# Cross attention: scores and row maxima of each head on that head's 64 array rows, without zero-padded query copies

### Which function is being tuned?

```python
Q = _split_heads(q @ Wq.T + bq)
K = _split_heads(k @ Wk.T + bk)
V = _split_heads(v @ Wv.T + bv)
scores = jnp.einsum('bhnd,bhmd->bhnm', Q, K) * scale      # L3: the mask is applied here
attn = jax.nn.softmax(scores, axis=-1)
out = jnp.einsum('bhnm,bhmd->bhnd', attn, V)
...
x = x + _L0_xattn_ref(_layernorm(x), ctx_1024, ctx_1024, ...)
...
x = x + _L3_xattn_ref(_layernorm(x), ctx_1024, ctx_1024, mask_Bx1xSxS2_ik1, ...)
```

### What does the change do?

The zero-padded tiles `QM` and `QE` (one block of columns per head) become a single `QE` with one block per pair of heads. Every score matmul is split into one for each head of the pair, on 50 rows from row 0 or row 64, and each writes its own PSUM bank; the same holds for a row-maximum chunk, with 48 rows. Chunks of the two heads of a pair now alternate. In the masked layer the mask matmuls, still over all 128 rows, come after the four score matmuls of the slot. The query is loaded once, and four clearing memsets fall away.

```diff
-    h, qt, j = c // (4 * QT), c // 4 % QT, c % 4
-    p, g = h // 2, h % 2
-    return h, qt, CSTEP * j, (p // HALF) * 16 + g * 8 + (p % HALF) * QT + qt, j
+    p, qt, j, g = c // (8 * QT), c // 8 % QT, c // 2 % 4, c % 2
+    return 2 * p + g, qt, CSTEP * j, (p // HALF) * 16 + g * 8 + (p % HALF) * QT + qt, j
+
+NROW = HD * NTERM + 2
...
-        QM = [sc.sb(f"QM{u}", [P, H, S], BF16) for u in range(2)]
-        QE = [sc.sb(f"QE{u}", [P, H, S], BF16) for u in range(2)]
+        QE = [sc.sb(f"QE{u}", [P, NPAIR, S], BF16) for u in range(2)]
...
-                    for dst in (QM[u], QE[u]):
-                        d = dst[rows, :, :].rearrange("r (p g) n -> r g p n", g=2)[:, g, pairs, :]
-                        sp.dma_start(d, q_src).then_inc(kq_loaded[u][half], 16)
+                    sp.dma_start(QE[u][rows, pairs, :], q_src).then_inc(kq_loaded[u][half], 16)
...
-            for t in QM + QE:
-                nc.gpsimd.memset(t[:, :, :].rearrange("p h q -> p (h q)").bitcast(F32), 0.0).then_inc(cleared, 1)
...
                 for e in range(2):
                     pair = 2 * quad + e
-                    out = sc_ps[slot % 2][0:rows, e, :]
-                    last = nc.tensor.matmul(out, K6[s.u][:, pair, t * P:t * P + rows],
-                                            QE[s.u][:, 2 * pair:2 * pair + 2, :].rearrange("p h q -> p (h q)"),
-                                            start=True, stop=not masked)
-                    if masked:
-                        last = nc.tensor.matmul(out.rearrange("p (h q) -> p h q", h=2), R["identb"][0:rows, 0:rows],
+                    for g in range(2):
+                        part = slice(64 * g, 64 * g + NROW)
+                        last = nc.tensor.matmul(sc_ps[slot % 2][0:rows, g, e * S:(e + 1) * S],
+                                                K6[s.u][part, pair, t * P:t * P + rows], QE[s.u][part, pair, :],
+                                                start=(e == 0), stop=(e == 1 and not masked),
+                                                skip_group_check=True, tile_position=(64 * g, 0))
+                if masked:
+                    for g in range(2):
+                        out = sc_ps[slot % 2][0:rows, g, :].rearrange("p (e q) -> p e q", e=2)
+                        last = nc.tensor.matmul(out, R["identb"][0:rows, 0:rows],
                                                 MT[s.u][0:rows, t, :].unsqueeze(1).broadcast_to([rows, 2, S]),
-                                                start=False, stop=True)
+                                                start=False, stop=True, skip_group_check=True)
...
-                nc.tensor.matmul(mx_ps[c % 2][:, 0:CH], QM[1 - s.u][:, h, qt * P:(qt + 1) * P],
-                                 K6[1 - s.u][:, h // 2, at:at + CH], start=True, stop=True).then_inc(top_full, 1)
+                part = slice(64 * (h % 2), 64 * (h % 2) + HD * NTERM)
+                nc.tensor.matmul(mx_ps[c % 2][:, 0:CH], QE[1 - s.u][part, h // 2, qt * P:(qt + 1) * P],
+                                 K6[1 - s.u][part, h // 2, at:at + CH], start=True, stop=True,
+                                 tile_position=(64 * (h % 2), 0)).then_inc(top_full, 1)
```

More of the change, by code:

```diff
@@ L497, in attention_stage @@
                 sc.sem(n) for n in ("mb_loaded", "mb_done", "mt_loaded", "mt_done"))
-        NDMA = 6
+        NDMA = 4
         o_cleared = sc.sem("o_cleared")
@@ L501, in attention_stage @@
         ones_set = sc.sem("ones_set")
-        NCLEAR = 6
+        NCLEAR = 2
         block = sc.block()
@@ L534, in load_max @@
                     row = 64 * g + HD * NTERM
-                    d = QE[u][row:row + 2, :, :].rearrange("r (p g) n -> r g p n", g=2)[:, g, pairs, :]
+                    d = QE[u][row:row + 2, pairs, :]
                     src = mrow[half].rearrange("a (g p q) n -> a g p (q n)", g=2, q=QT)[:, g]
@@ L792, in product @@
                     last = nc.tensor.matmul(o_ps[32 * k:32 * k + HD + 1, 0:S], V[s.u][0:rows, t, 4 * quad + k, :],
-                                            E[slot % 2][0:rows, k // 2, (k % 2) * S:(k % 2 + 1) * S],
+                                            E[slot % 2][0:rows, k % 2, (k // 2) * S:(k // 2 + 1) * S],
                                             start=(t == 0), stop=(t == KT - 1), tile_position=(0, 32 * k))
```

### What did one profiled run look like?

How to read it: one execution, slowest core, us unless ns; L and a number is a source line. 1 busy time by engine, 2 the same in 40 slices (tenths; PEclk the granted TensorE clock), 3 DMA queues, 4 the chain that set the end, 5 groups by cost and what they waited for, 6 DMA issues and landing times. The chain is left out here.

```text
span 6931.9 us, 120036 instructions
## 1 busy us (share of the span) xinstructions
PE 5547.3 (80%) x38396; PEld 2952.2 (43%) x38920; DVE 3978.8 (57%) x11395; ACT 2897.4 (42%) x4016; POOL 1332.1 (19%) x856
## 2 busy tenths in 40 slices
PE   3999999997577739999986596625999989899966
PEld 1333333332344429888875364411333333333324
DVE  5877877784655544444442333136666666666638
ACT  1555655566233323333332243211544444444554
POOL 1101111010333310000005100234323232332202
PEclk7999999998677759999987797756999999999985
DMA  3333332330100033222213221225343333333200
GB/s 102 68 77 77 70 70 59 72 72 2 34 19 24 5 93 72 61 68 66 64 52 116 62 82 40 80 68 123 83 86 87 81 74 86 82 87 78 57 4 12
DMA packets 374690, 452.57 MB, mean 65 GB/s; under 512 B 32136, under 2 KB 296496, under 8 KB 374144
## 3 DMA queue, kind: packets, MB, share of 16 engines
q1 hardware_dynamic: 351376, 367.83, 23.5%
q0 software_dynamic: 22784, 77.70, 3.8%
HBM read 321.37 MB, written 124.05 MB: 64 GB/s over the span
## 5 line engine op out<-in xcount | busy, mean ns | idle before, releaser
L639 ACT ACTIVATE L_at_E<-L_at_sc 128x1024 f32<-128x1024 f32 (+1 forms) x1664 | 1702.6, 1024 | 1588.5 <-PE L_at_sc L780 983.3
L690 DVE CUSTOM_DVE_ANT_0 L_at_junk<-L_at_mx,L_at_MB 128x401 bf16<-128x401 f32 x2048 | 1140.5, 576 | 648.6 <-PE L_at_mx L801 603.4
L801 PE MATMUL L_at_mx<-L_at_K,L_at_QM 128*128 128x401 bf16 x4096 | 1331.7, 350 | 172.0 <-DMA L_at_QE<-L_qs 86.5
L695 DVE TENSOR_REDUCE L_at_mpart<-L_at_mx 128x1 f32<-128x401 f32 x2048 | 1122.0, 572 | 331.8 <-PE L_at_mx L801 309.0
L792 PE MATMUL L_at_o<-L_at_E,L_at_V 128*9 128x256 f32 x13312 | 1034.8, 383 | 40.2 <-DVE L_at_osb L706 34.3
L776 PE MATMUL L_at_sc<-L_at_QE,L_at_K 128*128 128x512 bf16 (+1 forms) x2931 | 1019.0, 384 | 53.1 <-issue 44.4
L801 PEld LDWEIGHTS L_at_mx<-L_at_K,L_at_QM 128*128 128x128 bf16 x4096 | 399.5, 98 | 1338.8 <-DVE L_at_mpart L695 560.5
L2774 PE MATMUL L_at_c_ps<-L_at_band,L_at_A 128*128 128x129 f32 x6144 | 748.7, 279 | 24.4 <-issue 23.0
L2774 PEld LDWEIGHTS L_at_c_ps<-L_at_band,L_at_A 128*128 128x128 f32 x6144 | 720.6, 195 | 47.5 <-issue 27.0
L780 PE MATMUL L_at_sc<-L_at_MT,identb 128*128 128x512 bf16 (+1 forms) x1664 | 638.6, 384 | 53.3 <-issue 43.3
L2927 DVE CUSTOM_DVE_ANT_0 L_at_E<-L_at_c_ps,L_at_neg 128x256 f32<-128x256 f32 x512 | 198.1, 422 | 497.2 <-PE L_at_c_ps L2774 496.9
(11 more groups left out here) (439 smaller groups left out, 6511.7 us busy)
## 6 DMA issues: line engine op xcount, KB each, us to landing
L_ks<-L_at_kpart SPq DMA_DIRECT2D x192, 400.2 KB, 4.2
L_at_K<-L_ks SPq DMA_DIRECT2D x128, 600.4 KB, 10.8
L_at_band<-L_taps SPq DMA_DIRECT2D x128, 390.0 KB, 3.4
L_at_ctx<-in_ctxT_dram SPq DMA_DIRECT2D x32, 800.5 KB
L_at_mask_in<-in_mask_dram POOLq DMA_DIRECT2D x32, 800.5 KB, 4.6
L_at_mask_in<-in_maskT_dram POOLq DMA_DIRECT2D x32, 768.0 KB, 9.7
L_hk_ctxT<-in_ctxT_dram SPq DMA_DIRECT2D x16, 800.5 KB, 4.4
L2a_at_ctxT<-in_ctxT_dram SPq DMA_DIRECT2D x16, 800.5 KB
```

What stands on the lines that cost most here:

```text
L639: nc.scalar.activation(E[slot % 2][0:rows, :, :], sc_ps[slot % 2][0:rows, :, :], ACT.Exp, scale=SCALE).then_inc(exp_done, 1)
L690: nc.vector.tensor_tensor_reduce(out=junk[:, c % 2, :], in0=mx_ps[c % 2][:, 0:CH], in1=MB[1 - s.u][:, qt, at:at + CH], scale=1.0, scalar=- ...
L695: nc.vector.reduce_max(mpart[:, col, j:j + 1], mx_ps[c % 2][:, 0:CH], AX.X).then_inc(top_done, 1)
L801: nc.tensor.matmul(mx_ps[c % 2][:, 0:CH], QM[1 - s.u][:, h, qt * P:(qt + 1) * P], K6[1 - s.u][:, h // 2, at:at + CH], start=True, stop=Tru ...
```

### What were the times without the change?

| | before |
|---|---|
| measured time, median | 6956.02 us |
| span of the profiled execution | 6931.9 us |
| PE busy (all layers) | 5547.3 us, 80% |
| DVE busy | 3978.8 us, 57% |
| ACT busy | 2897.4 us, 42% |
| L0 stretch 500 to 1000 us: PE, DVE, ACT busy; granted clock | 464.52, 391.02, 298.78 us; 0.98 |
| L3 stretch 5200 to 5800 us: PE, DVE, ACT busy; granted clock | 553.78, 394.44, 284.70 us; 0.98 |

### What did the forecast say?

PE's instruction order was taken to set the pace in both cross-attention layers. Savings of 185 us in L0, about 90 in L3 and some 5 from loads and memsets gave 6956 - 280 = 6676 us, range 6480 to 6900.

### Did it help?

Change in run time: +2.8%.

The changed kernel takes 7147.59 us (median of 4 runs, 7120.11 to 7176.29) where the kernel before takes 6954.52 us: a ratio of 1.0279, 95% interval 1.0246 to 1.0311. It is slower by 2.8%; 6676 us had been forecast, in a range up to 6900 us. The granted clock of the whole execution was 0.83 to 0.84 in all four runs, and 0.87 in the runs of the kernel before that stand beside the experiments.

A forecast was written before the change was run, and what follows sets the result against it.

The forecast's parts named there:

- 275 us from shorter slots: Both cross-attention layers: 832 slots each, shorter by 0.22 us in L0 (185 us) and 0.11 us in L3 (about 90 us).
- Matmuls of the two heads stream at the same time: Score and chunk matmuls on PE: each pair overlaps, saving 0.21 us a slot at best on scores, 0.1 us on chunks.
- A change of tiling costs about 0.1 us, and L3 has two more: L3's slots: mask matmuls keep all rows, adding two changes of the array's tiling, 0.2 us a slot.
- 0.22 us saved per slot in L0, 0.11 in L3: Per slot over 832 slots: L0 at most 0.3 us less latencies, 185 us; L3 0.31 - 0.2, about 90 us.
- DVE's need against the mean slot: L0: DVE's reductions alone need 1.35 us of a 1.83 us slot, about 1.4 with its other work.
- The strongest way to end slower: Both layers' slots: halves don't overlap, weight loads partly exposed; 330 us more, 7290 us; chance of slower 0.13.

### Why was the prediction wrong?

Two costs of 64-row matmuls together ate more than the overlap gave: TensorE's clock, and changes of the array's tiling. The main cause of the slowdown is the clock. By the sum from the traces, the two attention layers got 208 us longer; the lower clock cost 114 us in L0 and 93 us in L3, while the slots at full clock gave 64 us in L0 and cost 60 us in L3, where changes of tiling ate the saving. Against the forecast both parts count: it wanted 275 us from shorter slots and got 4, and it put the clock's 207 us at nothing (the whole miss, by the medians, is 472 us).

- **"Matmuls of the two heads stream at the same time": right.** The four half-row scores take 0.21 us of TensorE where the two full ones took 0.43: from a chunk over four scores and a second chunk to the product go 0.50 us at full clock, for 0.38 us of columns on each half. With half of the score columns simply left out the kernel took 6694.73 us instead of 6951.25, so the columns are worth about 257 us where nothing has to be paid for them.
- **"A change of tiling costs about 0.1 us, and L3 has two more": right in size, and too few.** Each takes 0.10 to 0.11 us (scores to masks 0.32 us for 0.21 of columns, masks to chunk 0.54 for 0.43). Scores and masks of a slot last 0.86 us before and after. What was left out are the shared jobs, in 18 of 52 slots and in both layers, which use all 128 rows and now bring changes too. In L0 at full clock a slot without one typically went from 1.62 to 1.40 us, one with two transposes from 1.65 to 1.77, and the longest of those with a values job from 2.88 to 3.18 (medians). The 16 intervals with a shared job got 0.11 us longer on average, and 0.13 us shorter where half of the score columns were left out and nothing was tiled; the 0.24 us between is the size of two changes. The Trainium skill, "TensorEngine Tiling (Array Packing)", section Key Properties, says that changing the tiling mode drains the engine. The traces agree, with the 0.10 to 0.11 us for each change as its price here.
- **"0.22 us saved per slot in L0, 0.11 in L3": wrong.** At full clock L0's slot went from 1.751 to 1.673 us, 0.08 us less, and L3's from 2.167 to 2.240, 0.07 us more. In L0 the forecast took nearly all hidden columns for saved time. With 0.21 us of score columns left out of each slot, and no tiling at all, L0's slot shrank by only 0.10 us and L3's by 0.18, and 20 of L0's 51 intervals did not shrink; their length in slots of three chunks, 1.84 us with and without the columns, lies close to DVE's three reductions, 1.72 us. The forecast held DVE's need against the mean slot, 1.35 us, and not against those slots. The rest went to the changes around the shared jobs. Chunks tiled alone made a slot 0.16 us longer in L0; scores tiled alone changed nothing (6929.55 against 6936.13 us). In L3 the masks were the step: with them on 64 rows too, and the same columns, L3's attention took 1748 us instead of 2009, and the whole kernel 6909.38 us, a ratio of 0.9943 to before.
- **The clock, which the forecast put at nothing without a reason, was the main loss.** The slot was costed at 2.4 GHz throughout. TensorE's clock was granted at 0.875 in L0 instead of 0.984, and 0.927 in L3 instead of 0.980, with 25 and 16 falls to 1.2 GHz instead of 5 and 10. Many of the new falls come in the middle of a batch, without any long stall: TensorE was 91% busy by its records in the 20 us before one of them.
- **What lowers the clock is shown in part only.** Half of the score columns left out, with all rows filled, kept L0's clock at 0.98. Only the scores or only the chunks tiled, which have more changes of tiling in L0 than the full change has, kept it at 0.977 and 0.973, so the changes of tiling alone are not it. Issuing the paired half-row scores of L0 twice brought it back to 0.972, with 5 falls. And in the 100 us before the first exp of either layer, where TensorE makes almost only row-maximum chunks, the clock was 0.50 throughout in all four kernels with chunks on 48 rows, and 0.59 to 0.64 in the three with chunks on 128 rows. So the half-row chunks belong to the cause, though they do not suffice: between full-row scores they left it at 0.973. That it is the rows left empty which count fits all these runs. It is not shown apart from its rival, that the overlap leaves TensorE's columns streaming for less of the time: by the estimate from the records, they streamed in 0.67 of full-clock time in L0, against 0.72 with half of the score columns left out (0.68 with only the scores tiled, which speaks against the rival as the whole cause); and of the 127 steps between chunks before the first exp, 8 had the two chunks of a pair on top of each other. In L3 the clock came back to 0.972 with the masks in row pairs, and to 0.982 with the chunks on all rows. The Trainium skill, "TensorE: Matmul & The Clock Gate", Part 1, says that the gate follows how busy the engine has been recently. By the busy share of the profile's records this case does not bear it out, since 0.89 went with 0.98 in one kernel and 0.87 in the other; but these records overstate what streams, so whether the rule itself fails is open.
- **The strongest way to end slower was named wrongly.** It was that the halves would not overlap and that weight loads would be exposed. They overlap: a slot's four half-row scores and their four weight loads take no longer than the columns and one change of tiling (0.32 us for 0.21 of columns). That it would be slower had been given a chance of 0.13.

Open is why the half-row matmuls lower the clock: the rows left empty and the time saved by the overlap changed together, and no run holds one of them still. In L3 the holes at the masks and the half-filled chunks were both present; taking away either brought the clock back, so their shares there are not told apart; and the clock's cost in L3 is itself uncertain, since the same L3 code lost 83 us to it in another profile where 131 are counted here. The 17 us between the two attention layers were not traced to a cause; that stretch, whose code is the same but for L3's first chunks, took 3142 us with L0's scores issued twice and 3170 us with L3's masks on 64 rows, both on top of the change.

### What carries over to other kernels?

Before you put matmuls on half the array's rows, count the changes between tilings in the loop, the small odd jobs included: each took 0.1 us here, half of what the overlap of a slot's scores gave. Tiling some of the matmuls that follow one another and not the rest gives the saving back: with scores and chunks but not the masks tiled, L3 took 2009 us, with the masks as well 1748 (in a run that computes the mask otherwise), and untiled 1856. Ask also how much of the hidden column time lies on the path: leaving the columns out is a cheap test, and showed 0.10 of 0.21 us in L0. And read the granted clock beside the busy share: with half-row scores and chunks TensorE was 89% busy by its records and had the lower clock for a quarter of the time, which cost L0 114 us where its shorter slots gave 64.

### What did the runs show of the hardware that was not expected?

- The clock of L0's attention rose from 0.875 to 0.972 by issuing the same scores twice.
- Where TensorE makes almost only row-maximum chunks, ahead of each layer's first exp, chunks on 48 rows never left 1.2 GHz (granted 0.50 in four kernels), and chunks on 128 rows did for a part of the time (0.59 to 0.64 in three).
- A pair of masks split into 64 rows and 1 row did not overlap: for the tile of 65 tokens four 512-column mask matmuls took 1.30 us to the next chunk, where four on 64 rows each took 0.43 us.
- Half-row matmuls overlap across kinds: a row-maximum chunk and score matmuls of the other half started 0.01 us apart.
- At the lower clock the same chunk-and-scores group took 0.41 us to its second chunk where it took 0.24 us at full clock, and a slot of L0 2.37 us on average where it took 1.64 (means over whichever slots fell wholly into either level).
